# Low halves of late expert matrices on VectorE in four pieces, and two buffers for the scaled rows

## The diff under test

VectorE subtracts the late matrices in four pieces of 128x512, in tiles 2, 4, ... 16, one after each of the first two activation subtractions, one after the low half of the tile ahead, and one after the third activation subtraction. GpSimd no longer does it in tiles 1, 3, ... 15. `y_rows` becomes two buffers used in turn, and the scaling waits for the adds of two tiles before, not of one.

```diff
-        y_rows = sb("y_rows", [P, 512], F32)
+        y_rows = sb("y_rows", [P, 2, 2, D], F32)
...
             def gated(t):
 
                 dve.wait_ge(down_used, 4 * t + 4)
-                if not isinstance(t, int) or t >= 1:
-                    dve.wait_ge(add_done, 16 * places(t))
+                if not isinstance(t, int) or t >= 2:
+                    dve.wait_ge(add_done, 16 * places(t - 1))
                 for sub in range(subs(t)):
-                    dve.tensor_scalar(y_out[:, sub, :], down_bank[sub][:, 0:D], place_gate[:, bass.ds(places(t) + sub, 1)],
+                    dve.tensor_scalar(y_rows[:, bass.ds(t % 2, 1), sub, :].rearrange("p a d -> p (a d)"), down_bank[sub][:, 0:D], place_gate[:, bass.ds(places(t) + sub, 1)],
                                       1.0 / (W_SCALE * GATE_SCALE), ALU.mult, ALU.mult).then_inc(y_ready, 1)
...
-            def tile(t):
+            def mat_low(n, quarter):
+
+                if quarter == 0:
+                    dve.wait_ge(mat_ready, QUARTERS * n)
+                    dve.wait_ge(mat_hi_done, QUARTERS * (n + 1))
+                    apart(dve)
+                dve.tensor_tensor(mat_part(n, 1, quarter, 1), mat_staged(n, quarter, 1), mat_part(n, 0, quarter, 1),
+                                  ALU.subtract).then_inc(mat_ready, 1)
+
+            def tile(t, mat=None):
                 gelu_low(t, 0)
+                if mat is not None:
+                    mat_low(mat, 0)
                 gelu_low(t, 1)
+                if mat is not None:
+                    mat_low(mat, 1)
                 gated(t - 1)
                 xt_low(t + 1)
+                if mat is not None:
+                    mat_low(mat, 2)
                 gelu_low(t, 2)
+                if mat is not None:
+                    mat_low(mat, 3)
                 gelu_low(t, 3)
 
-            with dve.Fori(1, WIDE - 1) as t:
+            tile(1)
+            tile(2, EARLY)
+            tile(3)
+            with dve.Fori(1, LATE_MATS) as m:
+                tile(2 * m + 2, EARLY + m)
+                tile(2 * m + 3)
+            with dve.Fori(2 * LATE_MATS + 2, WIDE - 1) as t:
                 tile(t)
...
             for t in range(TILES):
                 if t + 3 < TILES:
                     gather(t + 3)
-                if t % 2 == 1 and t // 2 < LATE_MATS:
-                    mat_low(t // 2 + EARLY)
                 add(t)
```

More of the change, by code:

```diff
@@ L280, in xattn_ffn @@
         xt_lo = v_lo[:, :, :].rearrange("p a n -> p (a n)")[:, 0:2 * DC * TOK]
-        y_out = y_rows[:, :].rearrange("p (b d) -> p b d", b=2)
         bv_hi, bv_lo = (a[:, :, :].rearrange("p b d -> p (b d)").bitcast(F16) for a in (y_bias, x2))
@@ L1581, in add @@
                     pool.indirect_dma_start(out=out_flat, out_offset=bass.IndirectOffsetOnAxis(ap=place_id[:, places(t) + sub:places(t) + sub + 1], axis=0),
-                                            in_=y_out[:, sub, :], in_offset=None, compute_op=ALU.add).then_inc(add_done, 16)
+                                            in_=y_rows[:, t % 2, sub, :], in_offset=None, compute_op=ALU.add).then_inc(add_done, 16)
             pool.wait_ge(normed_stored, 16 * PAIRS)
```

## The computation

```python
routing_weights = softmax(einsum('bsd,de->bse', x, router_w))
topk_weights, topk_indices = top_k(routing_weights, 4)
topk_weights = topk_weights / sum(topk_weights)
h = gelu(einsum('bsd,edh->bseh', x, up_w))
expert_outputs = einsum('bseh,ehd->bsed', h, down_w)
output = sum(topk_weights[..., None] * take_along_axis(expert_outputs, topk_indices))
```

## Baseline

| | |
|---|---|
| median of three runs | 847.17 us (846.18 to 847.2) |
| profiled execution | 845.85 us, span 844.1 us |
| TensorE busy | 725.1 us, 86% of the span |
| VectorE busy | 490.1 us, 58% |
| ScalarE busy | 461.5 us, 55% |
| GpSimd busy | 369.0 us, 44% |
| TensorE's share of the chain that ended last | 67% |
| expert stage | from about 415 us to the end |

### Its profile

The page is one execution under the profiler, slowest core; times in us unless marked ns, Lnnn a source line. Parts: engine busy times, 40 slices in busy tenths (PEclk is TensorE's granted clock), DMA queues, the critical chain, the costliest instruction groups (busy, mean ns, idle before and its releaser), DMA issues.

```text
span 844.1 us, 22670 instructions
## 1 busy us (share of the span) xinstructions
PE 725.1 (86%) x7281; PEld 625.5 (74%) x7282; DVE 490.1 (58%) x1402; ACT 461.5 (55%) x1184; POOL 369.0 (44%) x369
## 2 busy tenths in 40 slices
PE   5889989898989888541889999888999999999996
PEld 3678878787878777431678787777788888888774
DVE  4767788888888887956255544545533333333332
ACT  4677877677767776510454654555444444444432
POOL 3003128181818190801265565566545444443432
PEclk9999999999999998875899999999999999999998
DMA  8202121212121110010223443342232322222321
GB/s 305 101 2 83 45 77 45 75 43 75 43 75 43 51 36 18 23 55 29 92 49 76 100 99 81 93 96 40 38 50 50 50 43 44 44 45 36 52 34 19
DMA packets 31657, 51.82 MB, mean 61 GB/s; under 512 B 4128, under 2 KB 26400, under 8 KB 29440
## 3 DMA queue, kind: packets, MB, share of 16 engines
q0 software_dynamic: 13632, 18.62, 13.1%
q1 hardware_dynamic: 16976, 25.32, 9.0%
q10 hardware_dynamic: 1008, 7.34, 2.5%
HBM read 37.77 MB, written 13.50 MB: 61 GB/s over the span
## 4 chain that ended last, share of the span: by engine, by line
PE 67%; DVE 18%; issue 7%; ACT 5%; DMA 1%; DVEq 1%; SPq 0%; POOL 0%; POOLq 0%; ACTq 0%
PE bank L486 20%; PE bank L487 19%; PE bank L488 19%; PE bank L532 3%; PE bank L526 2%; DVE rows L1076 2%; PE bank L502 2%; PE bank L518 1%; DVE pt L1026 1%; ACT pt L845 1%; DVE probs L1043 1%; DVE bn L1064 1%; DVE y_rows L1428 1%; DVE zt_lo L1026 1%; DVE lead L1119 1%
## 5 line engine op out<-in xcount | busy, mean ns | idle before, releaser
L1409 DVE TENSOR_TENSOR pt<-probs 128x512 f16<-128x512 f32 (+1 forms) x156 | 132.4, 852 | 249.1 <-ACT probs L978 249.1
L977 ACT ACTIVATE probs<-bank 128x512 f16<-128x512 f32 (+1 forms) x156 | 87.2, 559 | 203.5 <-PE bank L488 194.0
L1581 POOL DMA_INDIRECT out<-y_rows,place_id x71 | 114.8, 1618 | 189.9 <-DVE y_rows L1428 166.1
L486 PE MATMUL bank<-v_hi,e_w 128*128 128x256 f16 (+1 forms) x624 | 164.6, 267 | 10.2 <-issue 5.2
L486 PE MATMUL bank<-e_w,probs 128*128 x568 | 155.6, 274 | 16.3 <-DVE y_rows L1428 15.7
L488 PE MATMUL bank<-v_hi,e_w 128*128 128x256 f16 (+1 forms) x624 | 164.6, 267 | 0.0
L487 PE MATMUL bank<-v_lo,e_w 128*128 128x256 f16 (+1 forms) x624 | 164.2, 267 | 0.0
L487 PE MATMUL bank<-e_w,probs 128*128 x568 | 155.7, 274 | 0.0
L488 PE MATMUL bank<-e_w,pt 128*128 x568 | 155.4, 274 | 0.0
L836 ACT ACTIVATE probs<-probs,low 128x128 f32<-128x128 f32 x256 | 99.3, 392 | 7.0 <-DVE low L1043 6.8
L1570 POOL DMA_INDIRECT rows<-normed,place_id x71 | 73.0, 1028 | 53.5 <-issue 42.9
(11 more groups left out here) (212 smaller groups left out, 1728.3 us busy)
## 6 DMA issues: line engine op xcount, KB each, us to landing
stage<-in_expert_w SPq DMA_DIRECT2D x9, 1024.0 KB, 4.8
stage<-in_expert_w ACTq DMA_DIRECT2D x7, 1024.0 KB, 5.1
e_w<-in_attn_w SPq DMA_DIRECT2D x3, 768.0 KB, 8.1
x_in<-in_x SPq DMA_DIRECT2D x8, 256.0 KB, 4.5
ctxt<-in_ctx_t SPq DMA_DIRECT2D x8, 256.0 KB, 2.5
x_res<-in_x SPq DMA_DIRECT2D x8, 256.0 KB, 2.9
out<-x SPq DMA_DIRECT2D x8, 256.0 KB, 2.2
normed<-rows SPq DMA_DIRECT2D x8, 256.0 KB, 2.2
```

Source lines behind the costliest of these rows:

```text
L486: pe.matmul(dst, left_hi, right_hi, start=first, stop=False, skip_group_check=check)
L977: act.activation(act_hi[:, q, :, 0:width], flat, ACT.Gelu_apprx_tanh, scale=1.0 / W_SCALE).then_inc(gelu_hi_done, 1)
L1409: dve.tensor_tensor(act_lo[:, q, :, 0:width], act_f[:, q % 2, :, 0:width], act_hi[:, q, :, 0:width], ALU.subtract).then_inc(act_ready, 1)
L1581: pool.indirect_dma_start(out=out_flat, out_offset=bass.IndirectOffsetOnAxis(ap=place_id[:, places(t) + sub:places(t) + sub + 1], axis=0), ...
```

## Timing with the edit

The edit saved 1.7% of the run time.

| | before | after |
|---|---|---|
| median (lowest to highest, runs) | 846.67 us (845.83 to 847.2, 4) | 831.76 us (829.35 to 833.64, 4) |
| ratio, 95% interval | | 0.9825 (0.9808 to 0.9842) |
| profiled execution, its span | 845.85 us, 844.1 us | 832.22 us, 830.5 us |
| VectorE busy | 490.1 us | 478.2 us |
| GpSimd busy | 369.0 us | 337.1 us |

The change takes 14.9 us off. VectorE took on 32 more instructions and is busy for 11.9 us less.

A forecast was written before the change was run, and what follows sets the result against it. TensorE sets the expert stage's pace, leaving only its waits to gain: 15.7 less 6.5, about 9 us, plus 1 to 2 us of clock. Predicted 836.5 us, range 831.5 to 842.

The forecast's parts named there:

- The second buffer itself brings nothing: Expert stage: no gain from two row buffers, as VectorE has waited there for TensorE and ScalarE, not for the adds.
- All 15.7 us of waits could go: Expert stage, 420 to 800 us: TensorE's nine waits for scaled rows could vanish once GpSimd's subtraction leaves, 15.7 us.
- Pieces 0, 2 and 3 are hidden: Matrix tiles: the first falls into VectorE's wait for ScalarE's second GELU, the others come behind the scaled rows; no cost.
- Piece 1 costs 0.6 us, and up to 1.0 with its address arithmetic, in eight tiles: 5 to 8 us back: Between second activation subtraction and scaled rows in eight tiles: this matrix piece shows, giving back 5 to 8 us.
- Dips of the clock may go too, 1 to 2 us: Granted clock after stalls: one dip cost 1.7 us; shorter stalls may remove such dips, counted as 1 to 2 us.
- The way to the other side: Slower case: register work adds 0.15 us in each of 39 tiles, 2 us stalls stay; about 853 us, chance 0.06.

## Review

### Why the prediction was right, and low on the gain

The direction and the mechanism held; the gain was 14.9 us, not the forecast 10.7. The time, 831.76 us, lies only 0.3 us inside the range of 831.5 to 842, and two of the four runs lie below it, so that it fell inside was in part luck.

The main cause is that VectorE's subtraction stood still while GpSimd subtracted a matrix. Before, GpSimd's subtraction of a late matrix took 4.07 us, and a VectorE subtraction that takes 0.69 us alone took 4.7 to 5.0 us beside it, eight times in the expert stage; the scaled rows came late, and TensorE waited 15.7 us for them. After, with the subtraction moved to VectorE, the waits are 3.8 us. Putting a GpSimd subtraction of 3.61 us back at the same place, as extra work that nobody needs, made the kernel take 852.58 us, in one run; filling a buffer there for 3.53 us, which only writes, left it at 831.96 us. So it is neither GpSimd's time nor its queue, but what its subtraction does to VectorE's. That the reading does it, and not the computing, no run here separates.

The Trainium skill, "SBUF — State Buffer", section "Who interferes with whom", says that a VectorE instruction with two inputs in SBUF (the on-chip memory) contends with a GpSimd instruction that reads SBUF, and not with one that only writes it. The traces agree: 0.69 us beside the fill, 4.27 us beside the reading subtraction.

Not all VectorE work is held up. In the attention stage of the kernel before, GpSimd subtracts the early matrices:

```profile
143.99 2.13 POOL L1482 TENSOR_TENSOR e_w<-stage,e_w  x1
144.42 1.84 DVE L1119 TENSOR_TENSOR lead<-logit 128x128 f32<-128x128 f32 x1
...
196.16 2.14 POOL L1482 TENSOR_TENSOR e_w<-stage,e_w  x1
196.72 0.69 DVE L1026 TENSOR_TENSOR pt<-bank,pt 128x512 f16<-128x512 f32 x1 [0.91 <-ACT pt L845]
```

The first VectorE subtraction has both inputs in SBUF, as the activation subtraction has: it takes 1.84 us here, and 0.28 us at 104.30 us, where GpSimd's subtraction has ended. The second has one input in PSUM, the banks that TensorE writes: it takes 0.69 us, though it lies wholly beside GpSimd's. So it matters where VectorE's inputs lie, which speaks for the reading as the cause.

Point by point:

- "The second buffer itself brings nothing" held. With the two buffers alone the kernel took 845.55 us, a ratio of 0.9995 (0.9979 to 1.0011); with the matrix work moved alone and one buffer kept it took 832.82 us.
- "All 15.7 us of waits could go" held but for 0.3 us: with piece 1 moved behind the scaling as well, 0.3 us of them are left and the kernel takes 828.02 us.
- "Pieces 0, 2 and 3 are hidden" (the first, third and fourth of the four in a tile) held; with those three where they were and piece 1 moved, no more than those 0.3 us remain.
- "Piece 1 costs 0.6 us, and up to 1.0 with its address arithmetic, in eight tiles: 5 to 8 us back" was too much. Piece 1 stands between the second activation subtraction and the scaling. It costs about 0.45 us a tile, 3.5 us in the eight tiles; the other 0.3 us of the 3.8 us that are left is a ninth wait. The address arithmetic does not show: piece 1 begins 0.61 us after the subtraction ahead of it, as two subtractions do without it. And about 0.15 us of the piece is hidden: in a tile of the kernel before without a subtraction beside it the scaled rows end at 497.27 us, and TensorE first needs them at 497.41. This term was mis-sized by 6.5 - 3.5 = 3.0 us.
- "Dips of the clock may go too, 1 to 2 us" was too little. Before, the granted clock fell from 2.4 to 1.2 GHz after two of the eight stalls, at 1.7 us each; after the change both are gone, which gives 3.4 us. The prediction counted one of the two. That the stalls bring the dips about is inferred: between 420 and 650 us dips came in each of the three kernels that have the stalls (two, two and five dips), and in none of the four that don't. What decides after which stall one comes was not tried.
- The way to the other side, register work for the alternating buffer delaying every tile, did not come: with one buffer (832.82 us) and with two (831.76 us) the waits for the scaled rows are the same 3.8 us.

The two mis-sized terms, 3.0 us for piece 1 and about 1.9 us for the clock (3.4 less 1.5), less the 0.3 us of waits that stayed and 0.6 us by which TensorE's waits marked "issue" (for nothing that the profile shows) grew, make 4.0 us of the 4.2 us (14.9 less 10.7) by which the gain exceeded the forecast.

### What to carry to other kernels

Look at one instruction's length in the stage and out of it: a VectorE subtraction of 0.69 us that takes 4.7 us when GpSimd subtracts points to its cause, though GpSimd is off the critical path and over half idle; an extra instruction put in its place tests it. Beside a VectorE subtraction with both inputs in SBUF, GpSimd's subtraction cost VectorE about its whole length here, so 32 pieces of 0.69 us on VectorE were cheaper than eight GpSimd instructions of 4.07 us. When pieces are put between an engine's other work, the gap matters: ahead of the instruction that TensorE waits for, piece 1 cost 3.5 us in eight tiles, and behind it nothing that shows.

### What was not expected of the hardware

VectorE's held-up subtraction began first in the records and was still the one that waited. VectorE alone, kernel before:

```profile
479.42 5.01 DVE L1409 TENSOR_TENSOR pt<-probs 128x512 f16<-128x512 f32 x1 [2.08 <-ACT probs L978]
...
504.15 4.73 DVE L1409 TENSOR_TENSOR pt<-probs 128x512 f16<-128x512 f32 x1 [2.08 <-ACT probs L978]
```

GpSimd's subtractions beside them start at 479.80 and 504.25 us and take 4.07 us. VectorE was ahead by 0.38 us in the one and by 0.10 us in the other, and in both it ended 0.56 us after GpSimd, which is nearly the whole of its 0.69 us: the head start had done little of its work. The Trainium skill, "SBUF — State Buffer", section "SBUF: two separate sides", says that of a VectorE instruction with two SBUF inputs and a GpSimd instruction that reads SBUF, whichever starts first gets the shared ports for the whole instruction and the other blocks fully. That it blocks fully agrees, as at most 0.13 us of VectorE's 0.69 us was done by GpSimd's end; by the starts in these records VectorE came first, so the order that the rule goes by can't be read from them.

A second observation was not pursued. With the extra reading subtraction on GpSimd, the first add behind a stall took GpSimd 3.06 us to issue in four of the eight matrix tiles (at 487.26 us in one) and 1.86 us in the other four, where it takes 1.6 us in a plain tile. VectorE ran the same subtractions without a gap in both kinds, so what decides it is open.
